# Attention over edges: Q, K and V with edges on the partitions, and high-digit one-hot rows made by two engines

### Which function is being tuned?

```python
q_input  = concat([h_n[src], h_e], -1)          # [12500, 512]
kv_input = concat([h_n[dst], h_e], -1)
Q  = q_input @ Wq_w + Wq_b                       # [512, 256]
KV = kv_input @ Wkv_w + Wkv_b                    # [512, 512]
K, V = KV[:, :D], KV[:, D:]
scores = sum(Q * K over each head's 64) / sqrt(64)
attn = softmax of scores over the edges that share src (segment max, exp, segment sum)
out  = segment_sum(attn * V, src) @ Wo_w + Wo_b
h = layernorm(h_n + out)
h = layernorm(h + gelu(h @ ffn1_w + ffn1_b) @ ffn2_w + ffn2_b)
result = layernorm(x + h)
```

### What was edited?

Q, K and V are all made with the edges on the partitions: the edges' parts are the stationary operand and the weights move, for one column of 128 edges at a time, K and V together. The biases are written into the banks ahead of the matmuls, which all accumulate (`start=False`); four banks are touched once by matmuls before. The scores are a product on VectorE and a sum over each head's 64; the factor 1/8 moves into the attend stage. ScalarE copies the values out. In the first count ScalarE makes the high-digit one-hot rows of every second four columns, as Relu(1 - (iota - high)^2).

```diff
-        p_q = pb("p_q")
-        p_k = pb("p_k")
-        p_v = [pb(f"p_v{i}") for i in range(2)]
+        p_q = [pb(f"p_q{i}") for i in range(2)]
+        p_kv = [pb(f"p_kv{i}") for i in range(2)]
...
+        def by_scalar(i):
+            return i < T // J * J and i // J % 2 == 1
...
 # TensorE
-            def project(g, bank, w_hi, w_lo, col, parts, done):
...
-            def values(g, i):
...
-            def scores(g):
-                pe.wait_ge(e_qk, 2 * g + 2)
-                pe.wait_ge(e_qs, 2 * g + 2)
-                for m in range(KD):
-                    for j in range(columns_of(g)):
-                        mm = pe.matmul(p_q[:, j * HEADS + 2 * m:j * HEADS + 2 * m + 2],
-                                       qk[:, m, j * P:(j + 1) * P], head_pick[:], start=True, stop=True)
-                mm.then_inc(e_s, 1)
+            def rows_of(g, j, bank, w_hi, w_lo, parts, done):
+                u = g % 2
+                for i, (k, c) in enumerate(parts):
...
+                    hi, lo = in_hi[:, u, c, j * P:(j + 1) * P], in_lo[:, u, c, j * P:(j + 1) * P]
+                    pe.matmul(bank, hi, w_hi[:, k, :], start=False, stop=False, skip_group_check=True)
+                    pe.matmul(bank, hi, w_lo[:, k, :], start=False, stop=False, skip_group_check=True)
+                    mm = pe.matmul(bank, lo, w_hi[:, k, :], start=False, stop=(i == len(parts) - 1),
+                                   skip_group_check=True)
+                mm.then_inc(done, 1)
+            def queries(g, j):
+                if j < columns_of(g):
+                    t = g * J + j
+                    pe.wait_ge(e_bq, t + 1)
+                    rows_of(g, j, p_q[t % 2][:, 0:D], wq_hi, wq_lo, ((0, 0), (1, 1), (2, 4), (3, 5)), e_q)
+            def keys_values(g, j):
+                if j < columns_of(g):
+                    t = g * J + j
+                    pe.wait_ge(e_bkv, t + 1)
+                    rows_of(g, j, p_kv[t % 2][:], wkv_hi, wkv_lo, ((2, 4), (3, 5), (0, 2), (1, 3)), e_kv)
...
+            for bank in (*p_q, *p_kv):
+                mm = pe.matmul(bank[:, 0:P], ident[:], ident[:], start=True, stop=True)
+                pe.matmul(bank[:, P:2 * P], ident[:], ident[:], start=False, stop=True, skip_group_check=True)
+                mm = pe.matmul(bank[:, 2 * P:4 * P], ident[:], tri[:].unsqueeze(1).to_broadcast([P, 2, P]),
+                               start=False, stop=True, skip_group_check=True)
+            mm.then_inc(e_clear, 1)
...
             for g in range(NGE):
+                queries(g, 0)
+                turn_next(g, 0)
...
+                keys_values(g, 0)
                 find_k(g, 0)
+                turn_next(g, 1)
+                queries(g, 1)
+                turn_next(g, 2)
+                keys_values(g, 1)
                 find_k(g, 1)
+                turn_next(g, 3)
+                queries(g, 2)
+                turn_next(g, 4)
+                keys_values(g, 2)
                 find_k(g, 2)
+                turn_next(g, 5)
+                queries(g, 3)
+                keys_values(g, 3)
                 find_k(g, 3)
 # ScalarE
+            def query_bias(t):
+                if t < T:
+                    act.activation(p_q[t % 2][:, 0:D], bq_r[:], ACT.Copy).then_inc(e_bq, 1)
+            def query_rows(t):
+                if t < T:
+                    act.wait_ge(e_q, t + 1)
+                    if t >= 2:
+                        act.wait_ge(e_qk, t - 1)
+                    act.activation(q_sb[:, t % 2, :], p_q[t % 2][:, 0:D], ACT.Copy).then_inc(e_qs, 1)
+                    act.wait_ge(e_qs, t + 1)
+                    query_bias(t + 2)
+            def key_value_bias(t):
+                if t < T:
+                    if t >= 2:
+                        act.wait_ge(e_vo, t - 1)
+                    act.activation(p_kv[t % 2][:], bkv_r[:], ACT.Copy).then_inc(e_bkv, 1)
+            def value_rows(t):
...
+                act.wait_ge(e_qk, t + 1)
...
+                act.activation(row[:, b, j, 0:D], p_kv[t % 2][:, D:2 * D], ACT.Copy).then_inc(e_vo, 1)
...
+            def highs(q):
+                c, slot = q // 2 % 2, q * J % RING8
+                for j in range(J):
+                    t = q * J + j
+                    a = act.activation(far[:, c, j, :], iota_h[:], ACT.Square, bias=high_n[:, t:t + 1])
+                a.then_inc(s_far, 1)
+                if q * J >= RING8:
+                    act.wait_ge(s_hist, q * J + J - RING8)
+                act.wait_ge(s_far, q // 2 + 1)
+                act.activation(one_high[:, slot:slot + J, :], far[:, c, :, :], ACT.Relu, bias=1.0,
+                               scale=-1.0).then_inc(s_oneh, 1)
 # VectorE
+            def multiply(t):
+                j = t % J
+                dve.wait_ge(e_qs, t + 1)
+                dve.wait_ge(e_kv, t + 1)
+                dve.tensor_tensor(qk[:, j, :], q_sb[:, t % 2, :], p_kv[t % 2][:, 0:D], ALU.mult).then_inc(e_qk, 1)
+            def scores(g, i):
...
+                dve.tensor_reduce(row[:, b, 2 * i:2 * i + w, D:D + HEADS],
+                                  qk[:, 2 * i:2 * i + w, :].rearrange("p j (h d) -> p j h d", d=HD),
+                                  AXIS.X, ALU.add).then_inc(e_so, 1)
```

More of the change, by code:

```diff
@@ L117, in project_stage @@
         st_w = sb("st_w", [P, 4 * 2 * D])
-        bq_c = sb("bq_c", [P, KD])
-        bk_c = sb("bk_c", [P, KD])
-        bv_r = sb("bv_r", [P, D])
+        bq_r = sb("bq_r", [P, D])
+        bkv_r = sb("bkv_r", [P, 2 * D])
         tri = sb("tri", [P, P])
         below = sb("below", [P, P])
-        head_pick = sb("head_pick", [P, 2])
         ones = sb("ones", [P, P])
@@ L138, in project_stage @@
         low_c = sb("low_c", [P, T])
+        high_n = sb("high_n", [P, T])
         src_at = sb("src_at", [P, T], I32)
@@ L152, in project_stage @@
         one_high = sb("one_high", [P, RING8, P], BF16)
+        far = sb("far", [P, 2, J, P], BF16)
         high_at = sb("high_at", [P, 2, GE], BF16)
@@ L166, in project_stage @@
         in_lo = sb("in_lo", [P, 2, NC, GE], F32R)
-        q_sb = sb("q_sb", [P, KD, GE])
-        qk = sb("qk", [P, KD, GE])
+        q_sb = sb("q_sb", [P, 2, D])
+        qk = sb("qk", [P, J, D])
         row = sb("row", [P, KEEP, J, ROW])
         p_t = [pb(f"p_t{i}") for i in range(2)]
-        p_q = pb("p_q")
-        p_k = pb("p_k")
-        p_v = [pb(f"p_v{i}") for i in range(2)]
+        p_q = [pb(f"p_q{i}") for i in range(2)]
+        p_kv = [pb(f"p_kv{i}") for i in range(2)]
         p_seen = pb("p_seen")
@@ L192, in project_stage @@
         s_one = sem("s_one")
+        s_far = sem("s_far")
+        s_oneh = sem("s_oneh")
         s_hist = sem("s_hist")
@@ L210, in project_stage @@
         e_lo = sem("e_lo")
+        e_clear = sem("e_clear")
+        e_bq = sem("e_bq")
+        e_bkv = sem("e_bkv")
         e_q = sem("e_q")
         e_qs = sem("e_qs")
-        e_k = sem("e_k")
+        e_kv = sem("e_kv")
         e_qk = sem("e_qk")
-        e_v = sem("e_v")
         e_vo = sem("e_vo")
-        e_s = sem("e_s")
         e_so = sem("e_so")
@@ L246, in scat_count, with pair_count @@
             return sum(16 * columns_of(i) for i in range(g % KEEP, g + 1, KEEP))
-        def vo_count(g):
+        def pair_count(g):
             return sum(-(-columns_of(i) // 2) for i in range(g + 1))
@@ L285, in _ @@
             attr(1)
[L286 to L289, removed]
+            sp.dma_start(bq_r[:], bq.partition_broadcast(P)).then_inc(s_small, 16)
+            sp.dma_start(bkv_r[:], bkv.partition_broadcast(P)).then_inc(s_small, 16)
             sp.dma_start(wo_sb[:], wo.rearrange("(k p) n -> p k n", p=P)).then_inc(s_small, 16)
@@ L317, in _ @@
             sp.wait_ge(s_put, 16)
-            sp.wait_ge(s_small, 16 * (4 + len(columns) + len(broadcasts)))
+            sp.wait_ge(s_small, 16 * (3 + len(columns) + len(broadcasts)))
             for b in range(KEEP):
@@ L330, in _ @@
             pool.memset(zeros[:], 0.0).then_inc(s_zero, 1)
-            pool.memset(head_pick[:], 0.0).then_inc(s_zero, 1)
-            pool.wait_ge(s_zero, 4)
+            pool.wait_ge(s_zero, 3)
             pool.affine_select(out=ident[:], in_=ident[:], compare_op=ALU.not_equal, fill=1.0, base=0,
@@ L338, in _ @@
                                pattern=[[-1, P]], channel_multiplier=1).then_inc(s_const, 1)
-            for h in range(2):
-                pool.wait_ge(s_const, 3 + h)
-                pool.memset(head_pick[h * HD:(h + 1) * HD, h:h + 1], HD ** -0.5).then_inc(s_const, 1)
             def gather(g):
@@ L357, in scatter @@
                 pool.wait_ge(s_posi, g + 1)
-                pool.wait_ge(e_vo, vo_count(g))
-                pool.wait_ge(e_so, g + 1)
+                pool.wait_ge(e_vo, g * J + columns_of(g))
+                pool.wait_ge(e_so, pair_count(g))
                 pool.wait_ge(e_id, g + 1)
@@ L385, in _ @@
         def _(pe):
-            pe.wait_ge(s_const, 5)
+            pe.wait_ge(s_const, 3)
             pe.wait_ge(s_dig, 8)
```

(176 more changed lines are left out.)

### What does the profiler show before the change?

One profiled execution on the slowest core, in us unless ns is written; L12 is line 12 of the kernel. 1 busy time (PEld: TensorE's weight loads), 2 busy tenths in 40 slices (PEclk: granted clock), 3 DMA queues, 4 the chain that ended last, 5 costly groups with the idle time before them and its releaser, 6 DMA issues. The chain is left out here.

```text
span 3196.6 us, 62014 instructions
## 1 busy us (share of the span) xinstructions
PE 3057.0 (96%) x19327; PEld 2708.8 (85%) x19327; DVE 2335.3 (73%) x6661; ACT 1743.0 (55%) x3081; POOL 1681.2 (53%) x1131
## 2 busy tenths in 40 slices
PE   6999999949599999999999999999999999999996
PEld 2888888837499889889889899999999989998996
DVE  7566565647477777777777777777777777777776
ACT  1332222212256666666666666666666666666665
POOL 4455455323456556555565565555655655556552
PEclk8999999969799999999999999999999999999998
DMA  3333333156212112111111111111111111111111
GB/s 104 108 113 113 109 110 112 61 108 207 60 33 58 45 45 57 45 46 56 45 57 44 45 57 45 46 55 46 56 45 45 57 45 46 55 45 57 44 45 42
DMA packets 154603, 208.75 MB, mean 65 GB/s; under 512 B 64168, under 2 KB 113514, under 8 KB 154500
## 3 DMA queue, kind: packets, MB, share of 16 engines
q1 hardware_dynamic: 121584, 157.24, 17.2%
q0 software_dynamic: 32928, 50.34, 5.3%
HBM read 169.28 MB, written 77.92 MB: 77 GB/s over the span
## 5 line engine op out<-in xcount | busy, mean ns | idle before, releaser
L1369 ACT ACTIVATE p_a<-p_a,b_c 128x512 f32<-128x512 f32 (+1 forms) x784 | 512.6, 654 | 727.4 <-PE p_a L1302 715.1
L1416 DVE TENSOR_TENSOR a_lo<-p_a,a_hi 128x512 fp32r<-128x512 f32 (+1 forms) x784 | 538.4, 687 | 437.3 <-ACT a_hi L1375 412.4
L1316 PE MATMUL p_f<-w_hi,a_hi 128*128 128x256 f32 x3136 | 789.5, 284 | 6.7 <-DVE t_sb L1427 1.0
L1318 PE MATMUL p_f<-w_lo,a_hi 128*128 128x256 f32 x3136 | 781.9, 282 | 0.0
L1251 POOL DMA_INDIRECT z<-attn_rows,slot x392 | 397.6, 1014 | 462.5 <-ACT z L1360 341.1
L1316 PEld LDWEIGHTS p_f<-w_hi,a_hi 128*128 128x128 f32 x3136 | 590.1, 188 | 48.3 <-issue 16.2
L1297 PE MATMUL p_a<-h_hi,w_hi 128*128 128x512 f32 x1568 | 618.9, 395 | 0.7 <-ACT h_hi L1404 0.7
L1298 PE MATMUL p_a<-h_hi,w_lo 128*128 128x512 f32 x1568 | 614.4, 392 | 0.0
L1318 PEld LDWEIGHTS p_f<-w_lo,a_hi 128*128 128x128 f32 x3136 | 589.4, 188 | 28.2
L1261 POOL TENSOR_TENSOR x<-xt,be_r 128x1024 f32<-128x1024 f32 x98 | 235.7, 2405 | 528.4 <-DVE r L1531 528.4
L1375 ACT ACTIVATE a_hi<-p_a 128x512 fp32r<-128x512 f32 (+1 forms) x784 | 467.7, 597 | 72.0 <-ACT p_a L1369 0.4
(11 more groups left out here) (193 smaller groups left out, 5081.5 us busy)
## 6 DMA issues: line engine op xcount, KB each, us to landing
xt<-in_x_dram SPq DMA_DIRECT2D x97, 512.0 KB, 4.2
out_dram<-o SPq DMA_DIRECT2D x97, 512.0 KB, 4.9
got<-in_edge_attr_dram SPq DMA_DIRECT2D x24, 512.0 KB, 3.9
vt<-edge_rows SPq DMA_DIRECT2D x24, 512.0 KB, 4.8
attn_rows<-y SPq DMA_DIRECT2D x24, 512.0 KB, 3.1
z<-attn_rows,slot POOLq DMA_INDIRECT x392, 2.5
key_bc<-key_row SPq DMA_DIRECT2D x24, 256.0 KB, 3.9
high_bc<-high_row SPq DMA_DIRECT2D x24, 128.0 KB, 3.2
```

The costliest lines, as they stand in the source:

```text
L1316: pe.matmul(acc, tile, w2_hi[:, f, :], start=(f == 0 and j % 2 == 0), stop=False, skip_group_check=True)
L1318: pe.matmul(acc, tile, w2_lo[:, f, :], start=False, stop=False, skip_group_check=True)
L1369: act.activation(p_a[s][:, 0:n], p_a[s][:, 0:n], ACT.Gelu, bias=b1_c[:, f:f + 1]).then_inc(n_a32, 1)
L1416: dve.tensor_tensor(a_lo[:, s, 0:n], p_a[s][:, 0:n], a_hi[:, s, 0:n].bitcast(F32), ALU.subtract).then_inc(n_alo, 1)
```

### How long did it take before?

| what | value |
|---|---|
| time, median of 3 runs | 3199.76 us (3199.54 to 3200.0) |
| the profiled execution: its own time | 3198.34 us |
| its span in the trace | 3196.6 us |
| mean granted TensorE clock | 0.979 |
| TensorE matmul busy | 3057.0 us (96%) |
| VectorE busy | 2335.3 us (73%) |
| ScalarE busy | 1743.0 us (55%) |
| GpSimd busy | 1681.2 us (53%) |

### What happened to the run time?

Run time went down by 1.4%.

| | before | after |
|---|---|---|
| time, median of 4 runs | 3199.65 us (3199.38 to 3200.0) | 3155.49 us (3154.95 to 3156.41) |
| ratio | 1 | 0.9862 (95% interval 0.9845 to 0.9879) |
| the profiled execution: its own time, its span | 3198.34 us, 3196.6 us | 3154.96 us, 3153.1 us |

What follows compares the result with a forecast made beforehand. The prediction took TensorE to bound the edge stage and VectorE to pace the count. It summed 3199.8 - 44 (scores) - 8 (count) + 2 (clearing) + 2 (bank switches) = 3152 us, range 3136 to 3176 us.

Steps and rivals of the forecast that it cites:

- TensorE bounds the edge groups, so only what it issues counts: Edge stage: TensorE is busy 100.00 of 100 us, so the time follows what it issues.
- The projections neither gain nor lose by the new layout: Q, K and V matmuls of the edge groups: the sum of columns stays the same, so no change in time.
- more switches between banks: TensorE changing banks more often in the new layout: perhaps 2 us lost.
- The scores are worth 44 us: Edge groups: the 16 score matmuls per group go, 44.3 us of TensorE in all.
- A matmul of 2 columns still costs about 0.1 us: Edge groups: cost of one score matmul, contained in the 44 us without a reason given.
- VectorE's share hardly moves: Edge groups: VectorE trades two bias additions and two products for two reductions and four narrower products; busy share about the same.
- ScalarE gets 5 to 6 us more per group: Edge groups: bias, query and value copies add this to some 23 us; ScalarE a bit over half busy, off the path.
- The count gains 8 us: Count ahead of the groups: VectorE loses 48 of 98 high one-hot rows, at most 13 us, counted as 8.
- the clearing of four banks takes back about 2: Start of the kernel: clearing four banks with fp32 matmuls costs about 2 us.
- The way to the other side: Edge groups: TensorE waits 0.6 us in each of 98 columns, 59 us return, about 3211 us; slower had chance 0.06.

### Why was the prediction right?

The forecast was 3152 us with a range of 3136 to 3176, faster with a chance of 0.91; measured were 3155.49 us against 3199.65, a ratio of 0.9862 (0.9845 to 0.9879).

**The main cause** is that TensorE, which works almost without a pause through the edge groups (573.6 of 582.8 us before), no longer issues the 392 tiny matmuls that summed the scores. Leaving out 367 of them in the kernel before, with its layout and all its waits untouched, took the time to 3161.4 us, 38.1 us less; putting 384 such matmuls into the changed kernel took it to 3193.0 us, 37.5 us more. At 0.104 us each by the first of these, 392 are worth 40.7 us of the 44.2 (38.3 us at the 0.098 of the second). Most of the rest is the count, which ends 5.3 us earlier.

- *TensorE bounds the edge groups, so only what it issues counts.* Right. In the stretch from 300 to 400 us it is busy 100.00 of 100 both before and after, at full granted clock (1.00, the 2.4 GHz level).
- *The projections neither gain nor lose by the new layout.* Right. A group took 23.19 us before, 21.65 us with 15 of 16 score matmuls left out, and 21.61 us in the changed kernel. The one score matmul that was left is some 0.1 us, so the new layout costs about 0.06 us per group more than the old, 1.5 us in all; 2 us had been allowed for more switches between banks. The times give 1.3 us: the new layout with all one-hot rows on VectorE took 3162.3 us and the old one without 367 score matmuls 3161.4; 2.2 us of the first are its longer count, and 2.6 us of the second the 25 score matmuls that it kept. That the switches of bank are what costs it was not tested.
- *The scores are worth 44 us.* The mechanism is right, the term is too large by 3 us, and this is most of the error of the sum. It was taken as the busy time of the 384 score matmuls of the full groups, 44.3 us. Busy time includes the end of each run, which overlaps the next matmul; what TensorE gets back is the distance between starts, 1.70 us for 16 in the timeline and 0.104 us each by the time with 367 left out.
- *A matmul of 2 columns still costs about 0.1 us.* The forecast used this, in its 44 us, without giving a reason. The timeline shows the cost: each has its own stationary block of 128 by 128, and the 16 loads stand in one unbroken row of 1.86 us beside 1.84 us of matmuls. The Trainium skill's page "TensorE: Matmul & The Clock Gate", section "LDWEIGHTS (loading the stationary operand)", gives the columns of the block divided by 1.2 as the nanoseconds of a load; for 128 columns that is an estimate of 107 ns. The distance of 0.106 us in the trace agrees, although the duration that the profile shows for one such load is 0.19 us. No run changed the block, so that the load and nothing else sets the distance rests on this agreement.
- *VectorE's share hardly moves; ScalarE gets 5 to 6 us more per group and stays off the path at a bit over half busy.* Right in effect. VectorE's work in the groups was 347.05 us before and 347.39 after. ScalarE went from 29.13 us to 52.51 us in 100, which is 6.8 us and 11.3 us per group: 4.6 more, a little under the estimate. Making each bias copy twice raised the share to 71.52 and the time by 0.2 us, less than the runs of one kernel differ.
- *The count gains 8 us and the clearing of four banks takes back about 2.* The gain is right, the 2 us came out in part by luck. With all one-hot rows on VectorE again the changed kernel took 3162.3 us, 6.8 more, and its count ended 7.5 us later: 48 rows at the 0.16 us by which each delays the next start (7.7 us), not at the 0.275 us of its duration. That count still ended 2.2 us after the one of before. About 1.0 us of it is VectorE's wait for TensorE, busy with the clearing; 0.8 us is a stall of VectorE beside GpSimd that became longer (6.3 us before, 7.1 us there), which the forecast did not have.
- *The way to the other side, 0.6 us lost in each of 98 columns by the rounds through ScalarE and VectorE.* It did not happen: in the steady groups TensorE shows no pause (100.00 of 100), and with each bias copy made twice, 4 us more of ScalarE work per group, it still showed none.

The corrected sum is 3199.7 - 40.7 (scores) - 7.5 (rows of the count) + 2.2 (clearing and longer stall) + 1.5 (layout) = 3155.2 us, beside 3155.49 measured. That they meet to 0.3 us is luck, as the price of one score matmul is known to some 2 us of the sum and terms outside it do not quite cancel: in the profiled executions the stretch between count and groups was 0.6 us shorter, where the granted clock was 1.00 instead of 0.50, the groups gave 40.0 us where the sum has 39.2, and the attend stage took 197.1 us instead of 194.9.

The 2.2 us in the attend stage had not been forecast and do not seem to belong to the change. With code unchanged there up to a factor in one VectorE copy of 0.50 us, the same stretch took 197.1 us in the changed kernel, 195.3 us with the one-hot rows on VectorE, and 195.4 us with the doubled bias copies. TensorE has idled before the projections to `attn_rows`, starts them at a granted clock of 0.50 (its 1.2 GHz level), and in the changed kernel goes on so longer: in 5 us from about 1 us after their beginning the mean was 0.60, where the kernel before had 0.84, and their first 16 matmuls took 6.21 us instead of 5.18. In each pair the first line is of before, the second of the changed kernel, first busy times of the five engines in that stretch with the granted clock as the third number from the end, then the start and duration of the 16 matmuls.

```profile
695.00:700.00 5.00, 5.00 (x24) 3.90 (x22) 2.73 (x4) 0.01 (x1) 0.19 (x1) 0.84 0.28 51
```

```profile
649.00:654.00 5.00, 5.00 (x15) 4.04 (x14) 2.42 (x3) 0.00 (x0) 0.12 (x1) 0.60 0.19 25
```

```profile
693.58 5.18 PE L971 MATMUL p_y<-wo_sb,num 128*128 128x256 f32 x16
```

```profile
647.97 6.21 PE L1022 MATMUL p_y<-wo_sb,num 128*128 128x256 f32 x16
```

So the clock accounts for about 1.0 of the 2.2 us. Another 0.4 us had gone by when these stages reached their first `p_fd` matmul with `fade_all`, which waits for a DMA (39.7 us into the stage against 39.3); the other 0.8 us are open.

### What carries over to other kernels?

On an engine that never rests, price an instruction by the distance from its start to the next start, not by its duration or its group's busy time: both were too large here, by 11% for the score matmuls (44.3 us busy for 384, 39.9 us at 0.104 each) and by 70% for the one-hot rows (0.275 against 0.16 us). A matmul of two columns that reduces over partitions, with a stationary block of its own, cost 0.104 us here, nearly the 0.12 us of one with 256 columns; the product and the sum along the row that replaced it cost no time on a VectorE that is about 65% busy. When work is moved to another engine, doubling the moved work there is a cheap way to learn how much room is left.

### What did the runs show of the hardware that was not expected?

Both kernels lose 6 to 7 us in the count where nobody looked. VectorE's one-hot row of 0.3 us is shown with 7.51 us in the changed kernel, and it ends just as GpSimd is through with two subtractions of weights that follow one another (VectorE, GpSimd and TensorE lines of the timeline):

```profile
22.90 7.51 DVE L696 TENSOR_SCALAR one_low<-iota_l,low_c 128x391 bf16<-128x391 bf16 x1
...
23.48 2.36 POOL L370 TENSOR_TENSOR wq_lo<-st_q,wq_hi 128x1024 fp32r<-128x1024 f32 x1
...
25.78 4.50 POOL L370 TENSOR_TENSOR wkv_lo<-st_w,wkv_hi 128x2048 fp32r<-128x2048 f32 x1
...
30.63 0.51 PE L442 MATMUL p_seen<-one_low,one_high 128*128 128x391 bf16 x1 [7.25 <-DVE one_high L700]
```

Before the change two VectorE instructions share the loss (VectorE and GpSimd lines):

```profile
23.69 2.38 POOL L369 TENSOR_TENSOR wq_lo<-st_q,wq_hi 128x1024 fp32r<-128x1024 f32 x1
...
23.79 2.40 DVE L652 TENSOR_SCALAR one_low<-iota_l,low_c 128x391 bf16<-128x391 bf16 x1
...
26.03 4.51 POOL L369 TENSOR_TENSOR wkv_lo<-st_w,wkv_hi 128x2048 fp32r<-128x2048 f32 x1
...
26.11 4.48 DVE L653 TENSOR_SCALAR one_high<-iota_h,high_c 128x128 bf16<-128x128 bf16 x1
```

The Trainium skill's page "SBUF — State Buffer", section "Who interferes with whom", says that VectorE and GpSimd share a pair of ports as an exclusive lock, which `tensor_scalar` can take on VectorE in its two-port modes, so that the later one is blocked for the whole of the other's instruction. The trace of the kernel before agrees: the 2.40 and 4.48 us are those of the two subtractions (2.38 and 4.51). In the changed kernel VectorE's line starts 0.58 us ahead of GpSimd's and yet ends with it, so which of the two came first is not to be read from these lines. The loss is not the same in both: against their usual 0.2 to 0.3 us the two instructions before lose 6.3 us, the one afterwards 7.2, and it was so in all six profiled executions, two instructions in both kernels with the old code of the count, one of 7.4 to 7.5 us in all four with the new. Why VectorE gets one instruction in between the subtractions before and none afterwards is open. Moving those subtractions to another moment was not tried.
